# A two-layer language-model tower on one core: every loop of the five engines' programs written out as straight code

**Trace summary.** One profiled execution on the slowest core, in us unless ns is written; L12 is line 12 of the kernel. 1 busy time (PEld: TensorE's weight loads), 2 busy tenths in 40 slices (PEclk: granted clock), 3 DMA queues, 4 the chain that ended last, 5 costly groups with the idle time before them and its releaser, 6 DMA issues.

```text
span 2067.9 us, 30899 instructions
## 1 busy us (share of the span) xinstructions
PE 1861.3 (90%) x8504; PEld 1350.8 (65%) x8504; DVE 1041.5 (50%) x1848; ACT 703.5 (34%) x1634; POOL 490.9 (24%) x556
## 2 busy tenths in 40 slices
PE   4989888888799999998899999999993999979998
PEld 2655555555477777786468666766673877858777
DVE  2888888889653313212444545654553422222235
ACT  1655555555332111111434534543441311111111
POOL 2545444454200000000000331333226102111210
PEclk7666767677689999999887989998995999989999
DMA  3222222222200000001300100000001237757764
GB/s 125 87 88 81 77 97 77 82 85 88 42 1 0 1 1 0 0 1 41 116 1 1 42 35 10 29 20 12 6 7 47 72 110 222 226 159 218 219 178 149
DMA packets 74345, 147.38 MB, mean 71 GB/s; under 512 B 19840, under 2 KB 20352, under 8 KB 73472
## 3 DMA queue, kind: packets, MB, share of 16 engines
q1 hardware_dynamic: 59904, 121.01, 17.7%
q0 software_dynamic: 14336, 25.13, 5.5%
HBM read 99.07 MB, written 47.02 MB: 71 GB/s over the span
## 4 chain that ended last, share of the span: by engine, by line
PE 62%; DVE 17%; issue 8%; PEld 6%; ACT 2%; DMA 2%; POOL 1%; DVEq 1%; SPq 1%; POOLq 0%; PEldq 0%; ACTq 0%
PE psum L826 24%; DVE qt L1395 8%; PE psum L711 6%; PE psum L863 6%; PEld psum L826 6%; PE psum L1032 4%; PE psum L1048 3%; PE psum L751 3%; PE psum L812 2%; PE psum L1017 2%; DVE qm L1385 2%; PE psum L781 2%; PE psum L978 2%; DVE lg L1431 2%; PE psum L977 2%
## 5 line engine op out<-in xcount | busy, mean ns | idle before, releaser
L812 PEld LDWEIGHTS psum<-xdt,lg 128*128 128x128 f32 x1024 | 175.5, 254 | 131.9 <-issue 128.9
L1395 DVE COPY_PREDICATED qt<-qm,qt 128x520 f32<-128x520 int32 x224 | 252.7, 1173 | 5.9 <-ACT qt L1144 1.6
L1544 DVE TENSOR_TENSOR sg<-sg,psum 128x512 f32<-128x512 f32 (+1 forms) x76 | 52.2, 687 | 344.1 <-PE psum L826 344.1
L751 PE MATMUL psum<-segr,cst 128*128 128x512 f32 x256 | 209.1, 912 | 14.9 <-POOL segr L553 14.9
L812 PE MATMUL psum<-xdt,lg 128*128 128x16 f32 x1024 | 176.1, 308 | 43.5 <-DVE lg L1431 42.4
L1144 ACT ACTIVATE qt<-qm,lutb,lutd 128x520 f32<-128x520 int32 x256 | 194.7, 811 | 56.9 <-DVE qm L1381 56.8
L553 POOL TENSOR_TENSOR segr<-small,cst 128x512 f32<-128x512 f32 x128 | 151.0, 1186 | 164.0 <-DVE lg L1431 161.2
L1207 ACT ACTIVATE sg<-psum 128x512 f32<-128x512 f32 (+1 forms) x76 | 45.5, 599 | 306.2 <-PE psum L826 306.2
L826 PE MATMUL psum<-xhi,whi 128*128 128x512 f32 (+1 forms) x352 | 141.7, 403 | 6.9 <-DVE xlo L1584 6.9
L826 PE MATMUL psum<-xhi,wlo 128*128 128x512 f32 (+1 forms) x352 | 140.7, 400 | 0.0
L826 PE MATMUL psum<-xlo,whi 128*128 128x512 f32 (+1 forms) x352 | 140.3, 398 | 0.0
(11 more groups left out here) (227 smaller groups left out, 3609.9 us busy)
## 6 DMA issues: line engine op xcount, KB each, us to landing
wE<-in_wexp SPq DMA_DIRECT2D x32, 1024.0 KB, 7.3
wE<-in_wexp SPq DMA_DIRECT2D x32, 512.0 KB, 4.6
acc<-zrow SPq DMA_DIRECT2D x33, 256.0 KB, 4.0
qi<-in_lutidx SPq DMA_DIRECT2D x32, 260.0 KB, 2.9
wreg<-qt SPq DMA_DIRECT2D x32, 260.0 KB, 2.3
slots_x<-zrow SPq DMA_DIRECT2D x32, 256.0 KB, 3.0
xgE<-slots_x SPq DMA_DIRECT2D x32, 256.0 KB, 4.0
wE<-acc SPq DMA_DIRECT2D x32, 256.0 KB, 3.9
```

What stands on the lines that cost most here:

```text
L751: e.matmul(ps, cst[:, C_GT:C_GT + P], segr[:, g % 4, :, :].rearrange("p a b -> p (a b)"), start=True, stop=True).then_inc(act_full, 1)
L812: t = e.matmul(psum[:, 6 + odd, c:c + HP], lg[:, g % 4, h, :], xdt[:, odd, c:c + HP], start=True, stop=True)
L1395: x = e.copy_predicated(qt[:, c, t, :], qm[:, lv - 1, :], qt[:, c, t + w, :])
```

**Timings so far.**

| what | value |
|---|---|
| time, median of 3 runs | 2040.87 us (2039.25 to 2049.87) |
| the profiled execution, its span | 2067.9 us (only this time of it is on record) |
| instructions | 30899 |
| PE busy | 1861.3 us (90%) |
| PEld (weight loads, beside PE) | 1350.8 us (65%) |
| DVE busy | 1041.5 us (50%) |
| ACT busy | 703.5 us (34%) |
| POOL busy | 490.9 us (24%) |
| mean granted TensorE clock | 0.854 |
| instruction queues q8 and q14 | 0.75 MB and 0.48 MB |
| chain that ended last | PE 62%, DVE 17%, issue 8%, PEld 6% |

**Task.**

```python
h = token_rows(x)                          # 16 sequences x 128 tokens x 512, from a table of 128 rows
h = h + ssd(layernorm(h), ...)             # state-space layer, 32 heads           (stage B)
h = h + silu_ffn(layernorm(h), lut[idx])   # 512 -> 1376 -> 512, weights looked up (stage C)
h = h + attention(layernorm(h), ...)       # 16 heads, latent q and kv, rope       (stage D)
h = h + moe(layernorm(h), ...)             # 64 experts, top 4, and 2 shared ones  (stage E)
```

**Patch.** Every `with e.Fori(a, b) as x:` becomes `for x in range(a, b):`. The counter is then a Python number: the body is emitted once for each value, `at` returns its argument without a register, and `wait` waits on a constant and adds no `sem_inc(idle, 1)`.

```diff
         def each_sequence(e, body):
 
             body(0, 0, True, False)
-            with e.Fori(0, B // 2 - 1) as j:
+            for j in range(0, B // 2 - 1):
                 body(j, 1, False, False)
                 body(j + 1, 0, False, False)
             body(B // 2 - 1, 1, False, True)
...
         def each_group(e, body):
             body(0, True, False)
-            with e.Fori(1, 3) as g:
+            for g in range(1, 3):
                 body(g, False, False)
             body(3, False, True)
...
-            with e.Fori(0, NCHUNK // 2 - 1) as j:
+            for j in range(0, NCHUNK // 2 - 1):
                 for c in range(2):
                     load(2 * j + 2 + c, c)
                     store(2 * j + c, c)
...
-                with e.Fori(0, (NPAIR - 2) // 2) as j:
+                for j in range(0, (NPAIR - 2) // 2):
                     for q in range(2):
                         load_pair(2 * j + 2 + q, q)
...
-                with e.Fori(0, 3) as j:
+                for j in range(0, 3):
                     for c in range(4):
                         store_sequence(4 * j + c, 4 * j + c + 1)
                         load_sums(4 * j + 4 + c, c)
...
-            with e.Fori(2, NP - 1) as j:
+            for j in range(2, NP - 1):
                 attn(j, True, True, True)
...
-            with e.Fori(1, B // 2 - 1) as j:
+            for j in range(1, B // 2 - 1):
                 attn(j, True, False)
```

**After the run.** Faster: a run takes 3.4% less time than it did.

The straight-code kernel took 1978.96 us (1967.65 to 2005.63, 4 runs) against 2042.21 us (2039.25 to 2049.87, 4 runs): a ratio of 0.9659, 95% interval 0.9599 to 0.9719, or 70 us of 2042. (The ratio leaves out the slowest run, 2005.63 us at a mean granted clock of 0.873; the medians, which do not, lie 63 us apart.) The profiled execution spans 1965.8 us; its own time, 1967.65 us, is the shortest of the four.

What follows compares the result with a forecast made beforehand. TensorE was taken as busy for most of the span, so only gaps between its instructions or VectorE's lateness could be won: 20 + 11 + 8 + 6 = 45 us, so 1996 us, range 1972 to 2026 us.

Steps and rivals of the forecast that it cites:

- register work in D and E: Attention and expert-group stages: register work between waits, once removed, may give 6 us more.
- Stage B, 20 us: State-space layer: issue time of about 51 us between dependent VectorE instructions; straight code saves 14 to 25 us, 20 taken.
- Eight gaps: State-space layer: eight gaps between dependent instructions in a step shrink, giving 1.0 to 1.8 us a step over 14 looped steps.
- TensorE, named as the limit: State-space layer: TensorE limits the saving, being busy 403 of the 460 us at a granted clock of 0.70.
- Stage D, 11 us: Attention: VectorE stands still 2.98 us at a loop's end; five ends give 15 us, 11 counted for TensorE's other queued work.
- The clock: Whole kernel: the granted clock may not rise with the denser work, one reason for the range.
- Stages C and E, 8 us: Expert groups' back edge costs 6.63 us on the chain, 6 taken, and 2 for stage C.
- The way to a slower kernel: Endless instruction fetching stalls each of 14 state-space steps 3 us, expert fetches queue behind weight loads: about 2060 us; slower 0.06.

**Why the prediction came out as it did.**

The straight kernel took 1978.96 us against 2042.21 us, 63 us less by the medians and 70 by the ratio 0.9659. The main cause: VectorE's register work. Inside a loop each wait on a computed value was followed by a `sem_inc`, and values were worked out in between, 0.1 to 0.3 us at each dependent step. In stage D (attention) a looped VectorE was late for TensorE twice in most pairs, by 0.95 to 1.19 us and by 0.67 to 0.83 us, and behind the first gap the granted clock fell, so that 16 matmuls of 96x128 took 3.76 us instead of 2.03. With VectorE's attention loop alone put back into the straight kernel, 35 of the 70 us were lost again (ratio to the kernel before 0.983 instead of 0.9659); with TensorE's loop put back alone nothing measurable was (0.9688). On the chip where both ran, the two lie 33 us apart, 2011.15 and 1978.47 us; the runs of one kernel scatter over 26 and 28 us there, so this is half the gain only roughly. For stage B (the state-space layer) the same cause is read from the trace and not isolated by engine: issue time on a chain that lies mostly on VectorE fell from 51 to 23 us.

The forecast was 1996 us, 45 us less than before, in a range from 1972 to 2026 us: 20 us in stage B, 11 in stage D, 8 in stages C and E, 6 for register work in D and E. The time fell into the range, but in part by luck: stage D's term was about a third of the 36 us that straight code gave there, and nothing in the sum leads to the lower end of 1972 us.

- Stage B, 20 us: right in cause and size. It was read from the same pairs of instructions in the loop and in the straight last step, idle 0.54 us against none and 0.33 against 0.25. Eight gaps at these two differences would be 4.3 or 0.6 us a step; the 1.0 to 1.8 us taken was a judgement between, and 1.7 was measured. The stage is 23 us shorter in the trace, and straight code in stage B alone gave 24 us (ratio 0.9885, interval 0.9819 to 0.9952). TensorE, named as the limit, did not cap it: its busy time fell too, from 454 to 434 us, at a granted clock of 0.72 instead of 0.69.
- Stage D, 11 us for five standstills of 3 us of VectorE at the loop's end, and a share of 6 us for register work in D and E: this is the term that was mis-sized, and its cause was put in the wrong place. TensorE's queued work, for which the forecast took off 4 us, covered the standstill almost wholly; what it did not cover was the lateness some 30 us further on in the pair. Straight code in stage D alone gave 36 us (ratio 0.9826, interval 0.9755 to 0.9897). The standstill was in plain sight as one piece of 2.98 us, but it hardly counts in a pair: with VectorE's loop cut so that it came behind a pair's statistics, four of five looped pairs took 64.6 to 64.9 us and one 70.9, and with one standstill instead of five all took 64.5 us and more, against 60.6 in straight code. The register work, spread over pieces that are mostly under 0.2 us, makes nearly all of the gap. In time the first of these kernels is less clear: 1997.12 us, ratio 0.9758, so 20 us lost and not 35, while the second lost as much as the plain loop (2009.97 us, 0.982).
- The clock, of which the forecast said that it may not rise: it rose in stage D from 0.86 to 0.94 in the two traces, though with straight code in stage D alone it was only 0.90. Of the 4.2 us that a pair with VectorE looped cost over a straight one (64.8 against 60.6), the two gaps make 0.87 and 0.80 us, 1.7 us; the other 2.5 us lie in TensorE's busy time (62.8 against 60.1 us), at the lower clock.
- Stages C and E, 8 us: about right in kind. The traces show 4 and 16 us, of which 9.4 us lie at the loop's end between the expert groups (15.9 us became 6.5), where issue time of 6.63 us had been read. The Trainium skill, "Runtime: NRT & Kernel Launch", section "Instruction fetch mechanics", says that a taken branch whose target lies outside the page window held has to wait for that page to be fetched. This case's traces agree as far as they go: 2.98 and 6.63 us at the ends of long loop bodies, neither left in straight code; the fetch itself shows in none of them. C and E were not tried alone; by subtraction, 70 less 24 and 36, they are worth about 10 us, with an uncertainty as large as that.
- The way to a slower kernel, straight code that stalls for its instructions, 3 us in each step of stage B: it did not come. The instruction queues moved 0.28 MB more, and the steps of stage B became 1.7 us shorter.

What stays open: why the clock fell in some straight pairs too. With straight code in stage D alone, one pair took 60.6 us at 1.00 and the next 71.3 us at 0.83, with the same 0.23 us gap. That a gap brings the fall on is inferred: the fall stood behind every first gap of 0.95 us and more, in 29 pairs of five kernels, behind none of the six of 0.56 to 0.59 us, and behind 5 of 13 of 0.23 to 0.25 us. No run changed the gap alone, or the first gap without the second. Nor is it split which share of the remaining difference comes from the ScalarE and GpSimd loops: stage D with all four loops took 578 and 595 us in two traces, with VectorE's alone 559, with TensorE's alone 535, without any 536 and 558, and the spread of the clock is as large as what is sought.

**What to carry to other kernels.**

Where a dependent chain on one engine feeds another, count the register instructions between its links; pieces of 0.1 us each do not show among the longest waits, but compare a looped step with the same step in straight code, link by link. Then ask not only whether the fed engine has other work queued, but whether the chain's lateness leaves TensorE even one gap: the lower clock behind it can cost more than the gap, here 2.5 us behind gaps of 1.7 us. The one large standstill at a loop's end is easy to see and may be worth little (here 0.15 us of the gap); move it or thin it out before building on it.

**What was not expected of the hardware.**

- Behind a gap of 0.95 to 1.29 us in a stream of small fp32 matmuls the granted clock fell in all 29 looped pairs of five kernels (0.82 to 0.97 for the pair, and 16 products of 96x128 took 3.5 to 3.8 us instead of 2.03). Behind 0.56 to 0.59 us it stayed at 1.00 in all six pairs. Behind 0.23 to 0.25 us it stayed at 1.00 in 8 of 13 pairs and fell in five, to 0.83 in two of them.
- At the end of a loop VectorE stood still for 3.0 to 3.6 us (attention pairs), and 6.6 us passed on the chain before TensorE's next work (expert groups), with nothing that the trace shows to wait for.
- With VectorE's work in stage B packed closer, the mean of GpSimd's `segr` products rose from 1186 to 1322 ns and that of VectorE's `lg` products from 703 to 860 ns, though both did the same work.
